# Second cross-attention of a decoder block: keys and queries projected straight into transposed form, and two heads' values in one 32-column tile

**Profile.** The page is one execution under the profiler, slowest core; times in us unless marked ns, Lnnn a source line. Parts: engine busy times, 40 slices in busy tenths (PEclk is TensorE's granted clock), DMA queues, the critical chain, the costliest instruction groups (busy, mean ns, idle before and its releaser), DMA issues.

```text
span 2408.0 us, 45778 instructions
## 1 busy us (share of the span) xinstructions
PE 2141.2 (89%) x14920; PEld 1473.6 (61%) x14920; DVE 1397.4 (58%) x4650; ACT 1228.7 (51%) x4284; POOL 792.2 (33%) x721
## 2 busy tenths in 40 slices
PE   5885699999999999999976999968877999999898
PEld 3553567777777777777755888855554454554343
DVE  4665455666666666666661000028875776776676
ACT  4774455555555555555531112227773677677211
POOL 2333655555555555555501222223331000000000
PEclk9998799999999999999997999989999999999899
DMA  9920000000000000000007776620000000000000
GB/s 212 193 27 15 8 8 8 12 10 10 12 12 12 13 12 12 12 13 5 5 9 218 216 227 192 179 62 1 0 1 30 17 13 19 13 13 1 6 12 13
DMA packets 93631, 111.54 MB, mean 46 GB/s; under 512 B 9682, under 2 KB 86308, under 8 KB 93220
## 3 DMA queue, kind: packets, MB, share of 16 engines
q1 hardware_dynamic: 85892, 100.34, 15.6%
q0 software_dynamic: 7584, 9.21, 2.2%
HBM read 95.07 MB, written 31.12 MB: 52 GB/s over the span
## 4 chain that ended last, share of the span: by engine, by line
PE 63%; issue 21%; DVE 7%; ACT 5%; POOL 2%; DMA 1%; SPq 0%; DVEq 0%; POOLq 0%; ACTq 0%
PE bank L1772 17%; PE bank L1638 10%; PE bank L1932 6%; PE bank L1945 6%; PE bank L1798 5%; PE bank L1889 5%; PE bank L2082 5%; ACT arena L1430 4%; PE bank L1728 2%; PE bank L1784 2%; DVE arena L855 2%; PE bank L1825 1%; PE bank L2104 1%; PE bank L1651 1%; ACT arena L1456 1%
## 5 line engine op out<-in xcount | busy, mean ns | idle before, releaser
L1638 PE MATMUL bank<-ident,arena 112*122 112x112 f32 (+5 forms) x3140 | 417.9, 268 | 169.5 <-ACT arena L1456 33.4
L1638 PEld LDWEIGHTS bank<-ident,arena 112*122 112x122 f32 (+5 forms) x3140 | 345.1, 140 | 303.5 <-issue 149.3
L1489 ACT ACTIVATE arena<-arena 112x488 f32<-112x488 f32 x256 | 180.4, 705 | 368.5 <-DVE arena L1128 368.4
L1580 ACT ACTIVATE arena<-bank,arena 125x112 f32<-125x112 f32 x768 | 264.7, 393 | 121.6 <-DVE arena L1290 120.9
L717 POOL TENSOR_TENSOR arena<-arena,power 122x8 f32<-122x8 f32 (+1 forms) x160 | 262.6, 1641 | 113.6 <-DVE arena L1153 111.6
L1772 PE MATMUL bank<-c_rounded 128*122 128x512 f32 x768 | 290.9, 409 | 7.3 <-DVE X L1174 7.3
L1128 DVE CUSTOM_DVE_ANT_0 arena<-bank,arena 112x488 f32<-112x488 f32 x256 | 170.2, 665 | 159.7 <-PE bank L1798 150.1
L1160 DVE COPY arena<-bank 122x448 f32<-122x448 f32 x256 | 160.3, 626 | 148.8 <-PE bank L1638 146.9
L1430 ACT ACTIVATE arena<-arena 112x112 f32<-112x112 f32 x512 | 192.6, 381 | 76.6 <-DVE arena L855 76.5
L664 POOL TENSOR_TENSOR arena<-arena 112x448 f32<-112x448 f32 x128 | 120.4, 941 | 254.9 <-DVE arena L863 254.8
L1207 DVE TENSOR_SCALAR arena<-bank,arena 128x256 f32<-128x256 f32 x42 | 18.4, 481 | 300.5 <-PE bank L1945 300.5
(11 more groups left out here) (220 smaller groups left out, 4160.0 us busy)
## 6 DMA issues: line engine op xcount, KB each, us to landing
arena<-in_L_ffn_w SPq DMA_DIRECT2D x42, 1024.0 KB, 5.3
sorted_rows<-const_blank_rows SPq DMA_DIRECT2D x1, 16254.0 KB, 97.3
arena<-in_ctx SPq DMA_DIRECT2D x32, 375.0 KB
arena<-sorted_rows SPq DMA_DIRECT2D x21, 258.0 KB, 4.5
weights<-in_L_xattn_Wkv SPq DMA_DIRECT2D x1, 2048.0 KB, 13.2
weights<-in_L_ffn_We SPq DMA_DIRECT2D x2, 1024.0 KB
X<-in_x SPq DMA_DIRECT2D x1, 1792.0 KB, 9.6
token_sums<-X SPq DMA_DIRECT2D x1, 1792.0 KB, 10.5
```

The source lines that it names most:

```text
L1489: act.activation(c0_P[h % 2], c0_P[h % 2], ACT.Exp, bias=c0_neg[s][:, h:h + 1], scale=-1.0, accum_out=c0_sum[s][:, h:h + 1]).then_inc(sems ...
L1580: ins = act.activation(c1_P[c][:, j, g * L:(g + 1) * L], bank[u % 4][0:CTR, g * L:(g + 1) * L], ACT.Exp, bias=c1_neg[:, c, at:at + 1], acc ...
L1638: return pe.transpose(dst, src, ident[0:rows, 0:rows])
```

**Timings so far.**

- median of 3 runs: 2412.04 us (2409.03 to 2413.94)
- profiled execution: its own time: 2409.8 us
- its span: 2408.0 us
- TensorE busy over the span: 2141.2 us (89%)
- VectorE busy: 1397.4 us (58%)
- ScalarE busy: 1228.7 us (51%)
- GpSimd busy: 792.2 us (33%)

**Reference program.**

```python
def _L1_xattn_ref(queries, keys, values, Wq, bq, Wk, bk, Wv, bv, Wo, bo):
    q = (queries @ Wq + bq).reshape(N, L, H, D)
    k = (keys @ Wk + bk).reshape(N, S, H, D)
    v = (values @ Wv + bv).reshape(N, S, H, D)
    sm = jnp.einsum('nlhd,nshd->nlhs', q, k) / math.sqrt(D)
    sm = jax.nn.softmax(sm, axis=1)          # over the queries
    attn = jnp.einsum('nlhs,nshd->nlhd', sm, v).reshape(N, L, H * D)
    return attn @ Wo + bo
...
    x = x + _L1_xattn_ref(_layernorm(x, axis=-1), ctx_1024, ctx_1024, ...)
```

**Patch.** The projections of queries and keys take the weights as the stationary side, so that their results come out with features on the partitions: 8 heads of 16 features on 128 rows, without padding and without transposes behind them. The zeros of the block-diagonal queries come from a product with a mask (`c1_own`, which also holds the scale), done while the bias is added; the bias is now one number per partition. A group is every second one of 8 heads. The values of a head of an even group and of one of an odd group share a 32-column tile, with zeros in the other half, and the two groups accumulate in one PSUM region, so that the output projection has 2 blocks of 128 rows where it had 4 half empty ones. Values are projected for two context blocks in one bank and the third in another, after the keys. Fewer tiles are cleared at the start of the stage, and `c1_o` is loaded whole. The loads of the weights are changed to match, in the stage before (not shown).

```diff
...
+        "head_rows": (SCALE * (np.arange(128)[:, None] // DH == np.arange(H // 2)[None, :])).astype(f),
...
         a1_qkv, a1_proj, a1_bproj, a1_bqkv = w1(128, KC, 3 * D), w1(128, H // GR, D), w1(L, D), w1(L, 3 * D)
-        c1_q, c1_kv, c1_o = w1(128, KC, D), w1(128, KC, 2 * D), w1(128, H // GR, D)
-        c1_bq, c1_bkv, c1_bo = w1(L, D), w1(CTR, 2 * D), w1(L, D)
+        c1_q, c1_kv, c1_o = w1(128, KC, D), w1(128, KC, 2 * D), w1(128, KC, D)
+        c1_bq, c1_bk, c1_bv, c1_bo = w1(128, KC), w1(128, KC), w1(CTR, D), w1(L, D)
+        c1_own = w1(128, H // 2)
...
         c1_xn, c1_xnT, c1_ctxT = t(L, D), t(128, KC, L), t(128, KC, S2)
-        c1_qp, c1_kp = t(L, H, 32), [t(CTR, H, 32) for _ in two]
-
-        c1_qT, c1_kT = [t(128, H // GR, GR * L) for _ in two], [t(128, H // GR, S2) for _ in two]
+
+        c1_qT, c1_kT = [t(128, KC, H // 2, L) for _ in two], [t(128, KC, S2) for _ in two]
         c1_v = [t(CTR, CT, D) for _ in two]
         c1_P = [t(CTR, CT, GR * L) for _ in range(H // GR)]
         c1_vn = [t(CTR, CT, GR * 32) for _ in range(H // GR)]
         c1_neg, c1_sum, c1_inv = (t(CTR, H // GR, CT * GR) for _ in range(3))
-        c1_oT, c1_y = t(128, H // GR, L), t(L, D)
+        c1_oT, c1_y = t(128, KC, L), t(L, D)
...
         C1_VALUES, C1_PV = CT + 1, CT + 2
-        C1_TRANSPOSE, C1_Q, C1_QT = 0, 2, 4
-        C1_KV_AT, C1_KT_AT = {3: 0, 6: 1, 8: 2}, {5: 0, 7: 1, 10: 2}
+        C1_TRANSPOSE, C1_Q, C1_QT = 0, 2, (3, 4)
+        C1_K_AT, C1_V_AT = {4: 0, 6: 1}, {8: (0, 1), 9: (2,)}
...
         signal("c1_q_psum", 1, in_order=True)
-        signal("c1_q_ready", 1, in_order=True)
-        signal("c1_qT_psum", 1, credit=True, in_order=True)
-        signal("c1_qT_ready", 1, in_order=True)
-        signal("c1_kv_psum", CT, in_order=True)
-        signal("c1_kv_ready", 2 * CT, in_order=True)
-        signal("c1_kT_psum", CT, credit=True, in_order=True)
-        signal("c1_kT_ready", CT, in_order=True)
+        signal("c1_qT_ready", KC, in_order=True)
+        signal("c1_kT_psum", KC, in_order=True)
+        signal("c1_kT_ready", KC, in_order=True)
+        signal("c1_v_psum", 2, in_order=True)
+        signal("c1_v_ready", 2, in_order=True)
         signal("c1_score_psum", C1_UNITS, in_order=True)
...
                     gp.wait_ge(*ready("at_x", s, 2 * HALF - 1))
-                for padded in (c1_qp, *c1_kp, *c1_qT, *c1_vn):
+                for padded in c1_vn:
...
                 gp.wait_ge(f0_experts_set, 1)
-                for padded in (a1_proj, c1_o):
-                    gp.memset(padded, 0.0).then_inc(slots_zeroed, 1)
+                gp.memset(a1_proj, 0.0).then_inc(slots_zeroed, 1)
...
@@ -1233,38 +1232,28 @@
             def cross1_prepare(coming, step):
 
                 s, n = coming
-                if step == C1_Q:
+                if step in C1_QT:
+                    o = C1_QT.index(step)
                     v.wait_ge(*ready("c1_q_psum", s, n))
-                    v.wait_ge(*before("c1_qT_psum", s, n))
-                    v.tensor_tensor(c1_qp[:, :, 0:DH], bank[5][0:L, 0:D].rearrange("p (h d) -> p h d", d=DH),
-                                    c1_bq.rearrange("p (h d) -> p h d", d=DH), ALU.add)\
-                        .then_inc(sems["c1_q_ready"][s], 1)
-                if step == C1_QT:
-
-                    v.wait_ge(*ready("c1_qT_psum", s, n))
-                    for g in range(GR):
-                        ins = v.tensor_scalar(c1_qT[s][32 * g:32 * g + 32, :, g * L:(g + 1) * L],
-                                              bank[5][32 * g:32 * g + 32, 0:H // GR * L].rearrange("p (c q) -> p c q", q=L),
-                                              SCALE, None, ALU.mult)
-                    ins.then_inc(sems["c1_qT_ready"][s], 1)
-                if step in C1_KV_AT:
-                    j = C1_KV_AT[step]
-
-                    v.wait_ge(*(ready("c1_kT_psum", s, n, 1) if j == 2 else before("c1_kT_psum", s, n)))
+                    v.scalar_tensor_tensor(c1_qT[s][:, o, :, :],
+                                           bank[5][:, o * L:(o + 1) * L].unsqueeze(1).broadcast_to([128, H // 2, L]),
+                                           c1_bq[:, o:o + 1], c1_own.unsqueeze(2).broadcast_to([128, H // 2, L]),
+                                           ALU.add, ALU.mult).then_inc(sems["c1_qT_ready"][s], 1)
+                if step - 1 in C1_K_AT:
+                    o = C1_K_AT[step - 1]
+                    v.wait_ge(*ready("c1_kT_psum", s, n, o + 1))
+                    v.tensor_scalar(c1_kT[s][:, o, :], bank[6 + o][:, 0:S2], c1_bk[:, o:o + 1], None, ALU.add)\
+                        .then_inc(sems["c1_kT_ready"][s], 1)
+                if step - 1 in C1_V_AT:
+                    js = C1_V_AT[step - 1]
+                    at, m = js[0], len(js)
 
                     v.wait_ge(*freed("c1_vn_ready", s, n))
-                    v.wait_ge(*ready("c1_kv_psum", s, n, j + 1))
-                    v.tensor_tensor(c1_kp[j % 2][:, :, 0:DH], bank[6][0:CTR, 0:D].rearrange("p (h d) -> p h d", d=DH),
-                                    c1_bkv[:, 0:D].rearrange("p (h d) -> p h d", d=DH), ALU.add)\
-                        .then_inc(sems["c1_kv_ready"][s], 1)
-                    v.tensor_tensor(c1_v[s][:, j, :], bank[6][0:CTR, D:2 * D], c1_bkv[:, D:2 * D], ALU.add)\
-                        .then_inc(sems["c1_kv_ready"][s], 1)
-                if step in C1_KT_AT:
-                    j = C1_KT_AT[step]
-                    v.wait_ge(*ready("c1_kT_psum", s, n, j + 1))
-                    v.tensor_copy(c1_kT[s][:, :, j * CTR:(j + 1) * CTR],
-                                  bank[7][:, 0:4 * CTR].rearrange("p (c k) -> p c k", c=4))\
-                        .then_inc(sems["c1_kT_ready"][s], 1)
+                    v.wait_ge(*ready("c1_v_psum", s, n, at // 2 + 1))
+                    v.tensor_tensor(c1_v[s][:, at:at + m, :],
+                                    bank[6 + at // 2][0:CTR, 0:m * D].rearrange("p (j d) -> p j d", j=m),
+                                    c1_bv.unsqueeze(1).broadcast_to([CTR, m, D]), ALU.add)\
+                        .then_inc(sems["c1_v_ready"][s], 1)
 
             def cross1_values(s, n, c):
 
@@ -1273,12 +1262,13 @@
                 v.wait_ge(*ready("c1_inv_ready", s, n, c + 1))
 
                 v.wait_ge(*before("c1_pv", s, n, c + 1))
-                for j in range(CT):
-                    ins = v.tensor_tensor(
-                        c1_vn[c][:, j, :].rearrange("p (g d) -> p g d", g=GR)[:, :, 0:DH],
-                        c1_v[s][:, j, c * GR * DH:(c + 1) * GR * DH].rearrange("p (g d) -> p g d", g=GR),
-                        c1_inv[:, c, j * GR:(j + 1) * GR].unsqueeze(2).broadcast_to([CTR, GR, DH]), ALU.mult)
-                ins.then_inc(sems["c1_vn_ready"][s], 1)
+                o, odd = divmod(c, 2)
+                slot = slice(odd * DH, (odd + 1) * DH)
+                v.tensor_tensor(
+                    c1_vn[c].rearrange("p j (g x) -> p j g x", g=GR)[:, :, :, slot],
+                    c1_v[s][:, :, o * 128:(o + 1) * 128].rearrange("p j (g x) -> p j g x", g=GR)[:, :, :, slot],
+                    c1_inv[:, c, :].rearrange("p (j g) -> p j g", g=GR).unsqueeze(3).broadcast_to([CTR, CT, GR, DH]),
+                    ALU.mult).then_inc(sems["c1_vn_ready"][s], 1)
 
             def cross1_cycle(now, done, coming, later):
...
                     v.wait_ge(*ready("at_x", s, 2 * HALF - 1))
-                v.wait_ge(pads_zeroed, 17)
+                v.wait_ge(pads_zeroed, 12)
...
                         act.wait_ge(*ready("c1_pv", s, n))
-                        act.copy(c1_oT.rearrange("p c k -> p (c k)"), bank[4][:, 0:H // GR * L])\
+                        act.copy(c1_oT.rearrange("p c k -> p (c k)"), bank[4][:, 0:KC * L])\
                             .then_inc(sems["c1_oT_ready"][s], 1)
                     if now:
...
 
-            def cross1_prepare(coming, done, step):
+            def cross1_prepare(coming, now, done, step):
...
                     pe.wait_ge(*ready("c1_ctx_loaded", s, n))
-
+                    if now:
+
+                        pe.wait_ge(*ready("c1_v_ready", *now))
                     for c in range(KC):
...
@@ -1981,36 +1973,28 @@
                     ins.then_inc(sems["c1_ctxT_psum"][s], 1)
                 if step == C1_Q:
                     pe.wait_ge(*ready("c1_xT_ready", s, n, 1))
+                    for o in range(KC):
+                        for c in range(KC):
+                            ins = pe.matmul(bank[5][:, o * L:(o + 1) * L], c1_q[:, c, o * 128:(o + 1) * 128],
+                                            c1_xnT[:, c, :], start=c == 0, stop=c == KC - 1)
+                    ins.then_inc(sems["c1_q_psum"][s], 1)
+                if step in C1_K_AT:
+                    o = C1_K_AT[step]
+                    pe.wait_ge(*ready("c1_xT_ready", s, n))
                     for c in range(KC):
```

(68 more changed lines are left out.)

**Estimate beforehand.** TensorE was taken to bound the second cross-attention: 3.1 us less per 25.40 us cycle, 50 us for 16 batches, plus 4.5 us (memsets) and about 2 us (first preparation), gave 2412 - 57 = 2355 us, range 2337 to 2374 us.

**Effect.** Run time went down by 2.7%.

| | before | after |
|---|---|---|
| median | 2411.96 us (2409.03 to 2413.94) | 2347.84 us (2344.13 to 2350.12) |
| profiled execution, its span | 2408.0 us | 2348.3 us |

The ratio is 0.9731 (95% interval 0.9716 to 0.9747): 64 us faster, 7 us beyond the predicted 57 and inside the predicted range.

A forecast was written before the change was run, and what follows sets the result against it.

The forecast's parts named there:

- The work removed: TensorE, each second cross-attention cycle: sixteen transposes (about 1.8 us) and half the output projection (0.9 us) go, 2.7 us.
- VectorE was no bound: Second cross-attention: TensorE bounds; VectorE has about 18.0 us of work in a 25.40 us cycle and gets somewhat less.
- the term for the waits: TensorE, each cycle: the 0.28 us wait before key transposes and part of the 0.65 us one go, 0.4 us.
- The memsets: GpSimd, start of the stage: nine memsets taking 5.96 us become four small ones of about 1.4 us, saving 4.5 us.
- The first preparation: Start of the second cross-attention stage: the shorter first preparation saves about 2 us.

**Why the prediction was right, and which of its terms was too small.**

**Main cause.** TensorE bounds the second cross-attention, and the change takes 3.67 us of work and waits from it in each batch: the cycle fell from 25.40 to 21.73 us, and the stage as a whole gave 64.1 us in the traces, as much as the medians differ (2411.96 to 2347.84 us).

**The work removed was sized rightly.** The prediction counted 2.7 us per cycle: all sixteen transposes of queries and keys at 1.8 us, half of the output projection at 0.9. (By its own figures, 0.55 us for the queries' four and 0.48 for each four of the keys, it would be 1.99; the 0.55 is the length of the instructions, where the distance between starts is 0.39.) The traces give 1.83 (0.39 and 1.44) and 0.87 us; the projections in the new orientation cost the same (6.39 before, 6.38 after, queries, keys and values together). That this is what counts was shown by putting parts back. Sixteen transposes that nobody reads made the kernel 19.1 us slower; the output projection in four half-empty blocks made it 16.4 us slower. By the traces, 18.0 and 15.5 us of this lie in the second cross-attention itself.

**VectorE was no bound, as the prediction said.** It also lost 3.3 us of work per cycle, about as much as the cycle, and so looks like a cause on the page. Additions of nearly that size (3.0 us) put back on VectorE left the cycle at 21.73 us; so the amount of its work set no pace. In the trace of before, a VectorE copy of 128x500, 0.67 us, stood behind each four key transposes. The Trainium skill, in "TensorE: Matmul & The Clock Gate", Part 4 (PE-mode transpose), says that a transpose's "output goes to PSUM (so you need a DVE copy after)". The trace agrees. What TensorE lost by waiting for VectorE's results is counted under the waits.

**The step that failed is the term for the waits.** The prediction allowed 0.4 us per cycle for them and so 3.1 us for a cycle; 0.94 us beside the work went in the cycle read row by row, 0.85 of it marked waits, and over 13 cycles a cycle lost 3.67. Over the 14 cycles that have a batch to prepare and one to follow, 51.3 us went (47.71 and 3.59) where 3.1 us each would have been 43.4: 7.9 us, the size of the whole gap between the predicted 57 and the measured 64. It counted the wait of 0.28 us before the key transposes and only part of the 0.65 us before the first key projection, which moves one unit later. Both went whole; the wait before the query projection also fell, from 0.38 to 0.17 us, and the one before the last weighted sum grew from 0.29 to 0.58. The move takes all of the 0.65 us: ScalarE finishes the second copy of the transposed context at 2056.94 us, and the projection starts at 2057.00. With that projection alone moved back by one unit, the kernel took 2370.1 us, 22.3 us more (20.9 in the stage itself), since the wait came back (0.62 us) and a second one behind it (0.58 us for the divided values, which follow from the delayed scores). The Trainium skill, in "TensorE: Matmul & The Clock Gate", section "Architectural detail: the array is 16× 32×32, not 1× 128×128", states that ScalarE and VectorE take their instructions strictly first in, first out. The traces agree: the copy stood behind two units' exponentials. So one projection's place in TensorE's order was worth more of the stage, 20.9 us, than all sixteen transposes put back, 18.0 us.

**The place could not have been had alone.** In the kernel before, the same projection moved by one unit made it 9 us slower (2419.77 against 2410.41 us; 5.4 us in the stage itself): the key transposes then waited 1.49 us for a bias addition queued behind four query products. The direct projection removed that chain, and the place became free.

**The edges.** The memsets were predicted at 4.5 us and gave 4.47. The first preparation was predicted at about 2 us and gave 4.39 in this pair of traces; two other runs with the same preparation took 1.6 us longer for it at a lower granted clock (0.61 against 0.69), so the 4.39 is uncertain by about that. Why it is more than 2 was not tested: three round trips of projection, bias and transpose followed one another in it with no other work to hide them. Against that, the last two cycles and the end gave 3.94 us where two cycles at 3.1 would have given 6.2: the last cycle prepares no batch, so ScalarE's exponentials bound it before and after (18.12 of 20 us, 17.69 of 18). That these two misses cancel, 2.4 us and 2.3, is luck.

**What stays open.** With the transposes, the four blocks, the earlier key projection and the memsets all put back, the kernel took 2400.21 us; 10 us of the gain, 15.2 by the stage in the traces, stay with the direct form itself. By the marked waits (0.97 us per cycle there, 1.60 before) and the first preparation (9.11 us against 15.22) it is the waits around the padded projections, but no run put those back. Nor is it shown why one step of the experts behind the stage, which no edit touches, took 14.85 to 15.12 us at a granted clock of 0.73 to 0.75 in five of the six runs with something put back or moved, and 12.3 us at 0.91 before and after the change.

**What to carry to other kernels.**

Where one engine is busy for 94% of a stretch, count its rows by the distance between starts: what is removed came out right to a tenth of a microsecond per cycle. The waits need the same care: for each one look at when its releaser is done and what will run ahead of it in the new order, since a step that arrives 0.06 us after its operand and one that arrives one matmul too early differ here by 20.9 us of the stage. A producer that no longer needs a round trip through a second engine is worth its own time and also the freedom to be moved.

**What was not expected of the hardware.**

At the end of the stage the same matmuls take about double: eight parts of the output projection 3.73 us instead of 1.89, four parts 2.02 instead of 1.02. Windows of these projections, before and after the change:

```profile
2237.38:2241.10 3.72, 3.72 (x8) 2.27 (x8) 0.00 (x0) 0.00 (x0) 0.00 (x0) 0.50 0.00 0
```

```profile
2179.28:2181.30 2.02, 2.02 (x4) 1.03 (x4) 0.00 (x0) 0.00 (x0) 0.00 (x0) 0.50 0.00 0
```

The granted clock is 0.50 over them, the lower of its two levels (1.2 GHz), where it is 1.00 (2.4 GHz) in the cycles and still over 2170 to 2174 us after the change. Ahead of them TensorE had stood still for 2.77 us and then 0.72 us (after the change 3.24 and 0.55). So work that is removed from this drain of the stage, where the engine waits between steps and the clock has fallen, gave back 1.71 us, where the same work gave 0.87 us in a cycle.
